# Reordering the last tile's end: down LoRA chain by halves, scales first, stores divided anew between two queues

## What was changed

The down LoRA chain of the last tile runs in two halves of 256 tokens, and the first-chunk matmuls wait for the first half ahead of block 0 and for the second ahead of block 2. VectorE's order in the end changes: scales of blocks 2 and 3 come earlier, low parts of the transposed blocks ahead of the outputs. The row numbers that the last stores go to are loaded into registers before that end begins (nine on SyncE, seven on ScalarE) instead of in front of each block's stores. SyncE issued two stores of each block and ScalarE two; now SyncE issues 4, 2, 1, 2 and ScalarE 0, 2, 3, 2.

```diff
--- before.py
+++ after.py
@@ -58,6 +58,9 @@
 
 
 WARM_UP = 24
+
+LAST_BY_SP = [range(0, 4), range(0, 2), range(0, 1), range(0, 2)]
+LAST_BY_ACT = [range(0), range(2, 4), range(1, 4), range(2, 4)]
 PLAN_COLUMNS_STEP = 8
 PLAN_ORDER_STEP = 9
 WQ_FROM = FC - KC
@@ -352,7 +355,12 @@
                                   out_rows[at:at + SEQ, s, :]).then_inc(stored, 16)
 
         def store_wide(eng, tile, s, entries=range(SUB_ENTRIES)):
-            places = [entry_at(eng, wide_place(tile, SUB_ENTRIES * s + e)) for e in entries]
+            store_wide_at(eng, tile, s, entries, block_places(eng, tile, s, entries))
+
+        def block_places(eng, tile, s, entries):
+            return [entry_at(eng, wide_place(tile, SUB_ENTRIES * s + e)) for e in entries]
+
+        def store_wide_at(eng, tile, s, entries, places):
             eng.wait_ge(out_ready, WSUBS * tile + s + 1)
             for e, place in zip(entries, places):
                 eng.dma_start(out[bass.ds(place, 1), :, :].rearrange("a t n -> (a t) n"),
@@ -416,6 +424,9 @@
 
 
         last_bank = [ps_misc[:, :], pw_gate[:, :], pw_up[:, :], pw_td[:, :]]
+
+        def token_half(half):
+            return slice(half * TILE, (half + 1) * TILE)
 
         def last_dt(s):
             return wxs[:, :, s, :].rearrange("p a (k t) -> p a k t", k=KC)
@@ -701,8 +712,9 @@
                 for s in range(WSUBS):
                     outputs_of(last - 1, s)
                 end_of(last)
-                for s in range(WSUBS):
-                    store_wide(sp, last, s, range(0, 2))
+                places = [block_places(sp, last, s, entries) for s, entries in enumerate(LAST_BY_SP)]
+                for s, entries in enumerate(LAST_BY_SP):
+                    store_wide_at(sp, last, s, entries, places[s])
                 sp.wait_ge(stored, 16 * WENTRIES * WTILES)
 
             sp.dma_start(idx_places, lora_index).then_inc(index_in, 16)
@@ -1077,9 +1089,16 @@
                 with act.Fori(1, WTILES) as tile:
                     wide_tile(tile, False)
                 last = WTILES - 1
+                places = [block_places(act, last, s, entries) for s, entries in enumerate(LAST_BY_ACT)]
                 wide_act_hi(last, FC - 1, False)
-                wide_td_copy(last)
-                wide_td_hi(last)
+                act.wait_ge(td_done, FC * WTILES)
+                for half in range(2):
+                    nc.scalar.activation(td_low[:, token_half(half)], pw_td[PAIR:2 * PAIR, token_half(half)], ACT.Copy
+                                         ).then_inc(td_copied, 1)
+                for half in range(2):
+                    act.wait_ge(td_masked, WTILES + half)
+                    nc.scalar.activation(wact_first[FIRST_WIDTH:P, HI, token_half(half)],
+                                         td_full[:, token_half(half)], ACT.Copy).then_inc(td_hi, 1)
                 wide_normalise(last, 0, pw_down)
                 wide_normalise(last, 1, pw_down)
                 wide_dt_hi(last, 0, last_bank[0], last_dt(0))
@@ -1088,8 +1107,9 @@
                 wide_normalise(last, 3, pw_down)
                 wide_dt_hi(last, 2, last_bank[2], last_dt(2))
                 wide_dt_hi(last, 3, last_bank[3], last_dt(3))
-                for s in range(WSUBS):
-                    store_wide(act, last, s, range(2, SUB_ENTRIES))
+                for s, entries in enumerate(LAST_BY_ACT):
+                    if len(entries) > 0:
+                        store_wide_at(act, last, s, entries, places[s])
 
             act.wait_ge(ones_ready, 1)
             nc.scalar.activation(rinv[:, 0:1], ones[:, :], ACT.Silu)
@@ -1452,19 +1472,41 @@
                 def output(s):
                     wide_output(last, s, last_bank[s], x_late[s // 2][:, s % 2, :])
 
+                def td_sum(half):
+                    dve.wait_ge(td_copied, WTILES + half)
+                    nc.vector.tensor_tensor(td_full[:, token_half(half)], pw_td[0:PAIR, token_half(half)],
+                                            td_low[:, token_half(half)], ALU.add).then_inc(td_summed, 1)
+
+                def td_mask(half):
+                    dve.wait_ge(td_summed, WTILES + half)
+                    nc.vector.tensor_tensor(td_full[:, token_half(half)], td_full[:, token_half(half)],
+                                            mask_d[:, token_half(half)], ALU.mult).then_inc(td_masked, 1)
+
+                def td_lo(half):
+                    dve.wait_ge(td_hi, WTILES + half)
+                    nc.vector.tensor_tensor(wact_first[FIRST_WIDTH:P, LO, token_half(half)],
+                                            td_full[:, token_half(half)],
+                                            wact_first[FIRST_WIDTH:P, HI, token_half(half)].bitcast(F32),
+                                            ALU.subtract).then_inc(td_ready, 1)
+
                 wide_act_lo(last, FC - 1)
-                wide_td_mask(last)
-                wide_td_lo(last)
+                dve.wait_ge(mask_d_in, 16 * WTILES)
+                td_sum(0)
+                td_mask(0)
+                td_sum(1)
+                td_lo(0)
+                td_mask(1)
+                td_lo(1)
                 wide_scales(last, 0, pw_down)
                 wide_scales(last, 1, pw_down)
+                wide_scales(last, 2, pw_down)
                 wide_dt_lo(last, 0, last_bank[0], last_dt(0))
-                wide_scales(last, 2, pw_down)
+                wide_scales(last, 3, pw_down)
                 wide_dt_lo(last, 1, last_bank[1], last_dt(1))
-                wide_scales(last, 3, pw_down)
+                wide_dt_lo(last, 2, last_bank[2], last_dt(2))
                 output(0)
-                wide_dt_lo(last, 2, last_bank[2], last_dt(2))
+                wide_dt_lo(last, 3, last_bank[3], last_dt(3))
                 output(1)
-                wide_dt_lo(last, 3, last_bank[3], last_dt(3))
                 output(2)
                 output(3)
 
@@ -1750,11 +1792,14 @@
                                                 wd[:, wp, f, :], start=(f == 1 and n == 0), stop=False)
                 last.then_inc(down_done, 1)
 
-            def wide_first_down(tile):
+            def wide_first_down(tile, by_halves=False):
 
                 pe.wait_ge(bd_ready, tile + 1)
-                pe.wait_ge(td_ready, tile + 1)
                 for s in range(WSUBS):
+                    if s == 0:
+                        pe.wait_ge(td_ready, tile + 1)
+                    elif by_halves and s == 2:
+                        pe.wait_ge(td_ready, tile + 2)
                     for n, (ap, wp) in enumerate(PASSES):
                         last = nc.tensor.matmul(pw_down[:, s, :], wact_first[:, ap, s * P:(s + 1) * P],
                                                 wd[:, wp, 0, :], start=False, stop=(n == 2))
@@ -1836,7 +1881,7 @@
                 last = WTILES - 1
                 wide_lora_a_down(last, FC - 1)
                 wide_down(last, FC - 1, False)
-                wide_first_down(last)
+                wide_first_down(last, by_halves=True)
                 wide_transposes(last, 0, last_bank[0])
                 wide_transposes(last, 1, last_bank[1])
                 wide_ffn(last, 0, last_bank[0], last_dt(0))
```

## The computation

```python
def cond(x, ...):                     # x: 128 entries of 32 tokens, 512 features, float32
    gate = lora_add(x @ W_gate.T, x, A_gate, B_gate)     # F = 1376
    up   = lora_add(x @ W_up.T,   x, A_up,   B_up)
    act  = silu(gate) * up
    return lora_add(act @ W_down.T, act, A_down, B_down)
# lora_add(base, inp, A, B): base + 0.5 * (inp @ A[idx].T) @ B[idx].T, rank 16, one of 16 LoRAs for each entry

def ffn(h):
    amax = clip(max(abs(h), axis=-1), 1e-5)
    return (h / amax) @ LEVELS[weight_2bit].T * (amax * weight_scale) + bias

out = x + ffn(cond(x))
```

## Baseline

| what | value |
|---|---|
| median of 3 runs | 922.29 us (921.65 to 923.16) |
| the profiled execution's own time | 923.06 us |
| its span | 921.1 us |
| PE busy | 888.0 us (96%) |
| DVE busy | 349.0 us (38%) |
| ACT busy | 260.5 us (28%) |
| chain that ended last | PE 92%; SPq 2%; DMA 2%; DVE 2%; ACT 1% |
| last tile: PE idle, 905.50 to 911.83 us | 6.33 us with 5.07 us of matmuls |
| from 911.83 us on | no compute engine is busy; DMA share 0.33, 0.32 and 0.01 in the stretches up to 915.10, 918.40 and 921.10 us |

### Its profile

One profiled execution on the slowest core, in us unless ns is written; L12 is line 12 of the kernel. 1 busy time (PEld: TensorE's weight loads), 2 busy tenths in 40 slices (PEclk: granted clock), 3 DMA queues, 4 the chain that ended last, 5 costly groups with the idle time before them and its releaser, 6 DMA issues.

```text
span 921.1 us, 13664 instructions
## 1 busy us (share of the span) xinstructions
PE 888.0 (96%) x3930; PEld 715.6 (78%) x3930; DVE 349.0 (38%) x754; ACT 260.5 (28%) x448; POOL 81.9 (9%) x110
## 2 busy tenths in 40 slices
PE   2999999999999999999999999999999999999994
PEld 2778888888888887888888888888888888888873
DVE  3564345222642334422353324432254223542223
ACT  2442243111522124211242213411152222422112
POOL 0011003010030000300003100021003000201200
PEclk9899999999999999999999999999999999999998
DMA  3555121111112011120111102111111111210001
GB/s 96 141 171 174 33 61 36 44 34 30 42 42 55 23 35 49 29 67 11 49 47 38 46 13 54 54 37 34 31 46 46 49 29 32 58 32 25 12 15 49
DMA packets 45445, 45.38 MB, mean 49 GB/s; under 512 B 13168, under 2 KB 31984, under 8 KB 45392
## 3 DMA queue, kind: packets, MB, share of 16 engines
q1 hardware_dynamic: 43024, 41.85, 16.8%
q10 hardware_dynamic: 2368, 3.02, 1.2%
HBM read 36.44 MB, written 8.39 MB: 49 GB/s over the span
## 4 chain that ended last, share of the span: by engine, by line
PE 92%; SPq 2%; DMA 2%; DVE 2%; ACT 1%; issue 1%; DVEq 0%; ACTq 0%
PE pw_up L1705 25%; PE pw_down L1749 23%; PE pw_gate L1705 23%; PE ps_misc L1774 6%; PE pw_td L1738 4%; PE pw_down L1759 2%; PE pw_up L1715 2%; PE ps_misc L1705 2%; PE pw_gate L1715 2%; PE ps_misc L1766 1%; DMA wb_raw<-b_rows 1%; SPq L570 1%; DMA rows<-w_down 0%; DMA plan_room<-places 0%; SPq L307 0%
## 5 line engine op out<-in xcount | busy, mean ns | idle before, releaser
L1749 PE MATMUL pw_down<-wd,wact_split 128*128 128x512 f32 x960 | 232.5, 391 | 0.0
L1705 PE MATMUL pw_up<-wxs,wgu 128*128 128x512 f32 x948 | 229.4, 391 | 0.0
L1749 PEld LDWEIGHTS pw_down<-wd,wact_split 128*128 128x128 f32 x960 | 180.2, 188 | 44.5
L1705 PE MATMUL pw_gate<-wxs,wgu 128*128 128x512 f32 x864 | 211.4, 393 | 1.6 <-ACT wact_full L994 1.5
L1705 PEld LDWEIGHTS pw_up<-wxs,wgu 128*128 128x128 f32 x948 | 178.4, 188 | 38.6
L1705 PEld LDWEIGHTS pw_gate<-wxs,wgu 128*128 128x128 f32 x864 | 160.0, 188 | 35.1 <-issue 2.4
L1355 DVE TENSOR_TENSOR wact_full<-pw_up,wact_full 128x512 f32<-128x512 f32 (+1 forms) x87 | 60.0, 690 | 296.5 <-PE pw_up L1715 294.3
L994 ACT ACTIVATE wact_full<-pw_gate 128x512 f32<-128x512 f32 (+1 forms) x80 | 47.9, 599 | 276.2 <-PE pw_gate L1715 276.2
L1006 ACT ACTIVATE wact_split<-wact_full 128x512 fp32r<-128x512 f32 x80 | 50.5, 631 | 69.7 <-DVE wact_full L1355 69.7
L1360 DVE TENSOR_TENSOR wact_split<-wact_full,wact_split 128x512 fp32r<-128x512 f32 x80 | 55.7, 696 | 26.4 <-ACT wact_split L1006 26.3
L800 POOL TENSOR_TENSOR rows<-rows,bias 128x512 f32<-128x512 f32 x28 | 35.8, 1290 | 222.5 <-DMA rows<-x_tok 221.3
(11 more groups left out here) (119 smaller groups left out, 668.2 us busy)
## 6 DMA issues: line engine op xcount, KB each, us to landing
out<-rows SPq DMA_DIRECT2D x120, 64.0 KB, 1.6
rows<-x_tok SPq DMA_DIRECT2D x112, 64.0 KB, 1.8
rows<-w_gu SPq DMA_DIRECT2D x8, 512.0 KB, 4.3
x_raw<-x_feat SPq DMA_DIRECT2D x60, 64.0 KB, 1.8
x_more<-x_feat SPq DMA_DIRECT2D x60, 64.0 KB, 1.8
wb_raw<-b_rows SPq DMA_DIRECT2D x32, 92.0 KB, 2.9
low_room<-b_rows SPq DMA_DIRECT2D x32, 80.0 KB, 2.5
rows<-w_down SPq DMA_DIRECT2D x9, 256.0 KB, 4.2
```

The source lines that it names most:

```text
L1705: last = nc.tensor.matmul(bank, w, wxs[:, xp, k, :], start=(n == 0 and k == 0), stop=False, skip_group_check=(f == 0))
L1749: last = nc.tensor.matmul(pw_down[:, s, :], wact(ap, f)[:, s * P:(s + 1) * P], wd[:, wp, f, :], start=(f == 1 and n == 0), stop=False)
```

## Measured

Change in run time: -0.32%.

The changed kernel takes 918.88 us (median of 7 runs, 918.37 to 920.05) against 922.22 us for the kernel before (7 runs on the same chip): a ratio of 0.9968, 95% interval 0.9958 to 0.9977, so 3.3 us less. Forecast were 917.2 us, 5 us less.

What follows compares the result with a forecast made beforehand. No engine saturated: dependent short steps, then issue and landing of sixteen stores, set the end. Savings of 0.85 us (LoRA chain), 0.7 us (FFN) and 3.5 us (stores) were to give 917.2 us, range 915.5 to 919.5.

Steps and rivals of the forecast that it cites:

- The LoRA chain by halves: Last tile's down LoRA chain: half columns ready near 894.7, before TensorE runs dry at 895.24; saves the whole 0.85 us.
- Scales first, outputs later: FFN of the last four blocks: TensorE's waits of 0.37 and 0.36 us for low parts go, 0.7 us.
- The register loads ahead of the end on ScalarE: Registers loaded early may make ScalarE half a us late at 889.7, inside TensorE's slack, so no cost.
- The stores: Last sixteen stores: two short issues per queue after the last block, the last at about 910.9 to 911.2; 3.5 us saved.
- The prediction's landing: Last store, issued at about 910.9 to 911.2, lands 1.6 to 3.3 us later.
- the 2.7 us behind the last landing: End of the kernel: the time from the last landing to the end of the span stays at 2.7 us.
- The rival: Last stores: denser, they stall longer in both queues; with register loads delaying ScalarE beyond its slack, 924.5 us; slower given 0.02.

## Afterwards

### Why the prediction was right in its direction and 1.7 us too low

The forecast was 5 us less (917.2 us, 915.5 to 919.5). Measured were 3.3 us less (918.88 us), inside the range. The gain has two sources that add up: beside a kernel before of 921.87 us, the new order alone (chain by halves, scales first) gave 2.0 us (919.88 us, ratio 0.9978), the new stores alone (registers loaded ahead, stores divided anew) 1.3 us (920.6 us, ratio 0.9986).

- **The LoRA chain by halves: 0.85 us forecast, 1.0 us measured.** The mechanism held. The chain from the low-rank sum to the first-chunk matmuls was to be short enough that TensorE never waits. TensorE had stood idle for 0.85 us ahead of these matmuls and now doesn't; they start 2.54 us instead of 3.56 us after the low-rank sum is copied. A step of VectorE on half the columns took 0.42 us where the whole took 0.68, more than the half that was assumed, so the first half was ready 2.25 us after the copy began and not 2.1, in time all the same.
- **Scales first, outputs later: 0.7 us forecast, 1.2 us measured.** The mechanism held and the size was off. Only TensorE's two waits of 0.37 and 0.36 us ahead of FFN matmuls were counted. The rows count them from the end of the transposes just before, and with the operand ready the FFN matmuls start 0.25 us ahead of that end (901.23 us, the transposes of 900.88 us lasting 0.60). From the first FFN matmul to the last output's start it took 8.7 us instead of 9.9. The idle time of the weight loads for the same matmuls, 0.61 and 0.60 us in the kernel before, would have given it.
- **The register loads ahead of the end on ScalarE: no cost forecast, none measured.** Loading seven row numbers early was to make ScalarE at most 0.5 us late. It rounded the last chunk 0.2 us after VectorE's product was ready (888.56 and 888.36 us), and TensorE never waited for it.
- **The stores: 3.5 us forecast, 1.35 us measured. This term failed.** The prediction took the 1.6 us issue of before on ScalarE's queue as something that may recur and cost 1 us, left it out of its sum, and did not read the 1.91 us issue on SyncE's queue beside it. It went on with two short issues left on each queue after the last block: the last issue 0.6 to 0.9 us after the block was ready, and the landing 1.6 to 3.3 us after that. The last issue came 3.5 us after the block and the landing 5.1 us, because three issues were long again and ScalarE still had four stores to issue when the block was ready. What held is the part on the register loads: from the end of its last long issue to its next store ScalarE's queue needed 1.26 us before (915.02 to 916.28) and 0.15 us now (911.69 to 911.84).

The main cause of the outcome is thus the shorter chain of compute (2.2 us in the traces), and the reason why the stores gave so little is code loading. As TensorE leaves its branch of the program and jumps over the general program behind it (one branch instruction of 3.6 us, with a fetch inside), two packets of 16 KB of code are fetched, 1.0 and 1.7 us long, in the midst of the last stores. Store issues that meet one can take 1.2 to 1.9 us instead of 0.32 us: of the last sixteen issues of each of the eight traces, 18 ran beside such a packet and 7 of them were that long. With TensorE held in its branch until the stores had landed, none of the last sixteen issues of the changed kernel took over 0.81 us and the last landing came 3.0 us after the last block instead of 5.1. On the kernel before the same hold brought the landing from 6.6 us after the last block to 5.4, so 1.2 us. Up to the last landing the stores gave 1.4 us instead of 3.5. The 2.1 us that are missing are what the meeting of stores and fetches costs in the changed kernel: 1.2 us it had cost before already, and the forecast let them vanish, and 0.9 us is what it grew by, since the new stores run further into the fetches. That split rests on one or two traces of each kernel. The prediction's landing, 2.2 to 4.2 us after the last block, did hold with the fetches out of the way (3.0 us with TensorE held).

With the general branch left out of the code altogether, the changed kernel took 913.4 us, 8.2 us less than the kernel before beside it where the change alone saved 3.3: no 16 KB fetch within 15 us of the end, no store issue over 0.39 us, a last landing after 2.6 us, and 0.4 us from there to the end instead of 2.8. The prediction had taken the 2.7 us behind the last landing as fixed. They are mostly SyncE's own way out of its branch: 2.5 us from its branch at 913.48 us to its next record at 916.01 us, and 0.2 us without the general program.

The Trainium skill, "Runtime: NRT & Kernel Launch", section "Instruction fetch mechanics", has code refilled in blocks of 16 KiB by a DMA queue that the sequencer drives, and a taken branch to a target outside the window as a stall for the fetch. This kernel's packets of 16 KB, TensorE's branch of 3.6 us with a packet inside it, and the 4.9 us gained without the general program agree. The section also calls the cost of crossing a block boundary mostly hidden; these fetches came with a branch and met the stores of two other queues, where they cost 2 us up to the last landing, so here the measured price is the one to use. "Perfetto Trace Analysis", section "DMA Instruction — HWDGE (DVE, Sync)", has the profiled length of a DMA issue include the wait for the shared descriptor generator and its use. The issues of 1.35 us at 906.45 and 1.29 us at 906.51, on two queues and both ending at 907.80 us, agree with that.

The rival, that denser stores hold each other up, did not stand: the same sixteen stores of the changed kernel, their blocks as close together, ran without an issue over 0.81 us when TensorE was held and without one over 0.39 us when the general program was left out, and in both cases no 16 KB fetch fell among them.

What stays open: how often the fetches meet the stores from one execution to the next, since each kernel was traced in one or two executions; why some issues beside a packet stay short (11 of the 18); and how a single DMA engine comes to stop both queues. That one engine falls behind is inferred from landings that came one by one at the end of a run with a fetch among them (six, 0.17 to 0.25 us apart), not seen directly.

### What to carry to other kernels

Where a kernel's end is made of small stores, look in the DMA view for instruction packets there before pricing an issue at its median: a long issue in the trace of before may be a collision, as it was here, and then it moves with what started it. An engine that finishes early and then jumps, as TensorE did here, can load code while the others still store; keep a large untaken branch from lying between the work and the program's end. Holding the engine's exit back only moved the fetches behind the stores here, at 1.3 us more from the last landing to the end, and whether it gained time stayed open (918.22 against 918.88 us). Price a pipelined stretch of TensorE by the idle time of its weight loads too, not by that of its matmuls alone.

### What the runs showed of the hardware

- A 16 KB code fetch and the issue of a DMA collide. In the eight traces of this study, 559 issues each, 27 issues took over 0.9 us, and each of them overlaps a 16 KB instruction packet; the longest issue without one took 0.81 us. Not each issue beside a packet is long: 53 overlap one, so 26 of them stayed at or under 0.9 us, two from 908.40 us among them, of 0.37 and 0.32 us, with the new stores on the kernel before.
- With TensorE held, the first 16 KB fetch started 1.0 us after the last landing that released it, in three runs (912.03 - 911.03, 913.49 - 912.49, 917.47 - 916.45), and the second 3.3 to 3.5 us after the first.
- TensorE's branch out of its part took 3.5 to 4.0 us in the seven traces that have the general program behind it, and the first 16 KB packet started 1.0 to 1.3 us after the branch began.
- Leaving the branch costs 2.4 us at the end of the program: 2.8 us from the last landing to the end with the jump, 0.4 us without it.
